# Modulation remainders on 128 rows instead of 17 in a four-layer transformer kernel

**Profiler page.** One profiled execution on the slowest core, in us unless ns is written; L12 is line 12 of the kernel. 1 busy time (PEld: TensorE's weight loads), 2 busy tenths in 40 slices (PEclk: granted clock), 3 DMA queues, 4 the chain that ended last, 5 costly groups with the idle time before them and its releaser, 6 DMA issues.

```text
span 398.8 us, 7741 instructions; the slowest of 8 cores (392.4 to 398.8 us)
## 1 busy us (share of the span) xinstructions
PE 297.8 (75%) x2480; PEld 211.3 (53%) x2480; DVE 153.9 (39%) x435; ACT 119.8 (30%) x282; POOL 49.9 (13%) x71
## 2 busy tenths in 40 slices
PE   0795799915497597995988697995975798489447
PEld 0634664504385376454765575554853575267235
DVE  3622720114653535115364442024545453635221
ACT  1021021412035513136145332153344245304321
POOL 2465000092401101001010000000010000000000
PEclk9995655675599979569699797577898599759758
DMA  4765000000000000000000000000000000000000
GB/s 90 201 168 155 21 2 0 2 1 0 1 2 2 2 0 2 1 2 2 0 2 3 2 0 2 0 2 2 0 2 2 0 2 3 0 2 16 2 0 15
DMA packets 6277, 7.09 MB, mean 18 GB/s; under 512 B 1168, under 2 KB 5080, under 8 KB 6240
## 3 DMA queue, kind: packets, MB, share of 16 engines
q1 hardware_dynamic: 5696, 6.31, 6.0%
q10 hardware_dynamic: 544, 0.30, 0.4%
HBM read 6.31 MB, written 0.29 MB: 17 GB/s over the span
## 4 chain that ended last, share of the span: by engine, by line
PE 56%; DVE 17%; issue 13%; ACT 5%; POOL 4%; DMA 2%; DVEq 1%; SPq 0%; ACTq 0%; POOLq 0%
PE E_bank L895 8%; PE E_bank L1026 7%; PE S_bank L949 7%; PE E_bank L1027 6%; PE S_bank L971 5%; POOL hn_pow L369 3%; PE E_bank L915 3%; PE E_bank L986 3%; PE E_bank L926 3%; PE E_bank L916 3%; DVE max_pad L731 3%; DMA gain<-in_g 2%; DVE x L766 2%; DVE stats L633 2%; DVE gated L763 2%
## 5 line engine op out<-in xcount | busy, mean ns | idle before, releaser
L731 DVE TENSOR_REDUCE max_pad<-S_bank 128x4 f32<-128x512 f32 x64 | 40.5, 684 | 40.0 <-PE S_bank L949 40.0
L361 POOL TENSOR_TENSOR rstd<-var,neg_half 128x1 f32<-128x1 f32 x32 | 17.6, 550 | 294.8 <-DVE var L647 247.5
L500 ACT ACTIVATE probs<-S_bank 128x512 f32<-128x512 f32 x64 | 34.5, 597 | 47.9 <-PE S_bank L971 47.9
L532 ACT ACTIVATE gelu<-E_bank 128x512 f32<-128x512 f32 (+1 forms) x24 | 12.6, 524 | 89.1 <-PE E_bank L1027 89.1
L1026 PE MATMUL E_bank<-h2T,w_h 128*128 128x256 f32 (+1 forms) x80 | 33.8, 514 | 1.1 <-DVE h2T L669 1.1
L926 PE MATMUL E_bank<-ident,qk_pad 128*128 128x128 f32 x96 | 17.6, 328 | 18.7 <-DVE qk_pad L699 17.1
L903 PE MATMUL E_bank<-ident,normed 128*16 128x128 f32 x32 | 10.9, 348 | 27.3 <-DVE normed L659 18.1
L1027 PE MATMUL E_bank<-h2T_rem,w_h_rem 128*128 128x256 f32 (+1 forms) x80 | 30.2, 468 | 0.0
L949 PE MATMUL S_bank<-kT,qT 32*128 32x128 f32 x512 | 29.1, 361 | 1.4 <-DVE max_pad L731 1.0
L971 PE MATMUL S_bank<-qT,kT 32*128 32x128 f32 x512 | 25.5, 323 | 4.8 <-DVE qT L739 4.8
L949 PEld LDWEIGHTS S_bank<-kT,qT 32*128 32x128 f32 x512 | 24.8, 256 | 7.0 <-issue 7.0
(11 more groups left out here) (115 smaller groups left out, 444.9 us busy)
## 6 DMA issues: line engine op xcount, KB each, us to landing
w_h<-in_h_w SPq DMA_DIRECT2D x4, 504.0 KB
w_ada<-in_ada SPq DMA_DIRECT2D x4, 432.0 KB
w_f<-in_f_w SPq DMA_DIRECT2D x4, 288.0 KB
x<-in_x ACTq DMA_DIRECT2D x2, 144.0 KB, 3.0
w_o<-in_o_w SPq DMA_DIRECT2D x4, 72.0 KB
out_x<-x SPq DMA_DIRECT2D x4, 72.0 KB, 2.2
w_h_rem<-in_h_w SPq DMA_DIRECT2D x4, 66.9 KB
w_ada_rem<-in_ada SPq DMA_DIRECT2D x4, 57.4 KB
```

Of the source, the lines that this page charges most:

```text
L500: eng.activation(probs[b][:, j, :], S_bank[j][:, :], ACT.Exp, scale=float(HD) ** -0.5)\
L731: eng.tensor_reduce(max_pad[b][:, :].rearrange("p (c r) -> p c r", c=CH)[:, :, j * ROWS + MAX_ROW], S_bank[j][:, :].rearrange("p (c k) -> ...
```

**Starting point.**

| | before |
|---|---|
| median of 3 runs | 399.23 us (397.28 to 399.54) |
| profiled execution, its time | 400.39 us |
| its span on the slowest core | 398.8 us (cores 392.4 to 398.8) |
| granted TensorE clock, slowest core | 0.772 of 2.4 GHz |
| TensorE matmul busy | 297.8 us, 75% |
| VectorE busy | 153.9 us, 39% |
| ScalarE busy | 119.8 us, 30% |
| GpSimd busy | 49.9 us, 13% |
| share of the chain that ended last | PE 56%, DVE 17%, issue 13%, ACT 5% |

**Computes.**

```python
def _L2_cond_ref(x, c, qkv_w, qkv_b, out_w, out_b, w1, b1, w2, b2, ada_w, ada_b):
    mods = (jax.nn.silu(c) @ ada_w + ada_b)[:, None, :]
    m0, m1, m2, m3, m4, m5 = jnp.split(mods, 6, axis=-1)
    y = _modulate(_layer_norm(x), m0, m1)
    x = x + m2 * _attention(y, qkv_w, qkv_b, out_w, out_b)
    y = _modulate(_layer_norm(x), m3, m4)
    y = jax.nn.gelu(y @ w1 + b1, approximate=True)
    x = x + m5 * (y @ w2 + b2)
    return x
```

**Change tried.**

`w_ada_rem` and `silu_rem` become 128 rows tall. The weights' 128 rows are cleared before the 17 are loaded over them, by VectorE for the first layer and by GpSimd for the others, and the loads wait for the clears. silu's vector is filled with 1.0 on all rows as before; its first 16 rows are then overwritten. Since `gates_of` takes the number of rows from the tile, and `shifts_of` the whole tile, both products use 128 rows. No other line changes.

```diff
-        w_ada_rem = [sb(f"w_ada_rem{l}", [REM + 1, 6 * DIM]) for l in range(LAYERS)]
+        w_ada_rem = [sb(f"w_ada_rem{l}", [128, 6 * DIM]) for l in range(LAYERS)]
...
-        silu_rem = sb("silu_rem", [REM + 1, SEQS])
+        silu_rem = sb("silu_rem", [128, SEQS])
...
                 eng.dma_start(w_ada[l][:, :], t[f"ada{l}"][0:128, :]).then_inc(setup[f"ada{l}"], 16)
-                eng.dma_start(w_ada_rem[l][:, :], t[f"ada{l}"][128:DIM + 1, :]).then_inc(setup[f"ada{l}"], 16)
+                if l:
+                    eng.wait_ge(setup["rows_clear"], 2 * l - 1)
+                else:
+                    eng.wait_ge(setup["ada_rows_clear"], 1)
+                eng.dma_start(w_ada_rem[l][0:REM + 1, :], t[f"ada{l}"][128:DIM + 1, :]).then_inc(setup[f"ada{l}"], 16)
...
             def load_main(l):
                 if l:
-                    eng.wait_ge(setup["rows_clear"], l)
+                    eng.wait_ge(setup["rows_clear"], 2 * l)
...
             def clear_weights():
                 for l in range(1, LAYERS):
+                    eng.memset(w_ada_rem[l][:, :], 0.0).then_inc(setup["rows_clear"], 1)
                     eng.memset(w_h_rem[l][:, :], 0.0).then_inc(setup["rows_clear"], 1)
...
                 eng.memset(silu_rem[:, :], 1.0).then_inc(setup["silu"], 1)
+                eng.memset(w_ada_rem[0][:, :], 0.0).then_inc(setup["ada_rows_clear"], 1)
                 eng.memset(w_h_rem[0][:, :], 0.0).then_inc(setup["first_rows_clear"], 1)
```

More of the change, by code:

```diff
@@ L184, in blocks_kernel @@
             "x0", "x1", "w_main0", "w_main1", "w_main2", "w_main3", "w_late0", "w_late1", "w_late2", "w_late3",
-            "rows_clear", "first_rows_clear", "o_rows_clear", "c", "ada0", "ada1", "ada2", "ada3",
+            "rows_clear", "first_rows_clear", "ada_rows_clear", "o_rows_clear", "c", "ada0", "ada1", "ada2", "ada3",
             "gain", "head_gain", "ident", "neg_half", "h1_ones", "h2_ones", "ones", "tables", "pads", "mixes", "same",
```

**Outcome.** New time over old: 0.942, so faster.

| | before | after |
|---|---|---|
| median | 399.38 us | 375.34 us (374.37 to 376.48, 4 runs) |
| ratio, with 95% interval | | 0.942 [0.937, 0.946] |
| profiled execution, its time | 400.39 us | 376.48 us |
| span of the slowest core | 398.8 us (core 7) | 374.9 us (core 6) |
| granted TensorE clock of that core | 0.772 | 0.818 |

The time fell by 24.0 us, more than the 15 us forecast; it lies 0.7 us under the low end of the range. The shift products are 8 pairs a layer, not the 16 of the kernel's description: there are 16 products, each recorded as two matmuls.

A forecast was written before the change was run, and what follows sets the result against it. TensorE's own stream was taken to set the pace, its gate blocks held at clock 0.50. From 399.2 us, minus 9 in the blocks, minus 7 behind them, plus 1 taken back, gave 384 us, with 8 chances in 10 for 376 to 395.

The forecast's parts named there:

- The clock rises inside the gate blocks, some four microseconds in: Gate blocks of layers 1 to 3: with full rows TensorE's clock should rise from 0.50 some four microseconds in.
- the feared case: Strongest opposing case: zero rows count for nothing, so the time is 400 us; within 1% had 0.09.
- The number of rows doesn't alter a matmul's own time: Gate products on TensorE: 17 and 128 rows take 1.32 and 1.33 us, so rows may alter only the clock.
- The gate blocks were to lose 9 us in all: Layers 1 to 3: the last 6 us of each gate block take 3 at the faster clock, saving 9 us.
- Behind the blocks 7 us less 1: Work behind each gate block starts fast, about 2.5 us a layer, 7 us in all, with 1 us taken back.
- the 1 us taken back for ScalarE and VectorE: Allowance of 1 us for places where ScalarE or VectorE then ends last and the clock falls again.
- the clock follows the occupied rows: TensorE's granted clock stays at 0.50 with 17-row or 32-row products and rises about four microseconds into 128-row ones.
- The clears cost nothing on the path: VectorE's clear takes 0.77 us while it waits for the condition vector; GpSimd's three lie ahead of work it waits for.
- The fear that the faster stream would let the clock fall where it had been full: Opposing case: the faster stream runs into waits and the clock falls, giving 400 us; within 1% had 0.09.

**Why the prediction was right in direction and too small.**

The main cause of the 24.0 us is the gate products of layers 1 to 3: with them alone put back to 17 rows the kernel took 394.9 us, with the shift products alone put back 380.2 us, against 375.3 after the change and 400 before. It acts in two ways, a stall that vanished and a clock that rises. With the remainder products at 65 rows one core had lost the stalls and its clock rose in no gate block; it took 388.4 us, against 396.7 for the median core before and 371.6 after. By that, an estimate from one core, the clock gave some 17 us and the stalls some 8. The forecast of 15 us was for the clock alone, so most of what it lacked is the stalls.

- The clock rises inside the gate blocks, some four microseconds in: right. Before, none of 24 blocks (8 cores, 3 layers) left 0.50, that is 1.2 GHz, although TensorE streamed without a pause in the records; after, all 24 reached 1.00, at 3.0 to 6.1 us from their start, 4.4 in the mean. So the feared case, in which rows of zeros count for nothing and the time stays at 400 us, did not come.
- "The number of rows doesn't alter a matmul's own time": this is the step that failed. The forecast compared the recorded lengths, 1.33 us for 128 rows and 1.32 for 17, but both stood in a stream that alternated heights, and both paid for it. From start to start a product took 1.25 us at 1.2 GHz in that stream and 0.96 once all had 128 rows (0.68 and 0.49 us at 2.4 GHz). At full clock the weight load of before began with its own product, both at 24.79 us of the trace; after the change one begins 0.24 us ahead of its product. With 64 rows the step was still 1.25 us and with 65 rows 0.96; with 17 rows kept and half the changes of height taken out by reordering, a block fell from 10.12 to 8.94 us at an unchanged clock.
- The Trainium skill, in "TensorEngine Tiling (Array Packing)", section Key Properties, says that changing the tiling mode drains the TensorE, and its section on configurations lists row modes of 32, 64 and 128 rows. The step between 64 and 65 rows agrees with that, and so does the one between equal and different heights, if a plain product of up to 64 rows counts as one in such a mode, which no run here shows by another means. In "TensorE: Matmul & The Clock Gate", Part 3, it says that LDWEIGHTS overlaps a running matmul only when the row groups differ; here the 128-row products overlapped their loads (24.56 us against a product at 24.80), and those of different heights did not, so the measurement decides against it as worded.
- The gate blocks were to lose 9 us in all: mis-sized. They went from 10.12 to 6.33 us on average, 3 x 3.79 = 11.4 us. By the block that stayed at 0.50 throughout with 65 rows (8.05 us), the lost stalls are 2.07 us of a block, 6.2 in three, and the clock 1.72, 5.2 in three, where the forecast had 9 for the clock: without the stalls the blocks are shorter, and the clock rose later than four microseconds in most of them.
- The shift products weren't in the sum: missed. They went from 4.41 to 3.58 us a layer on average over 8 cores, 2.5 us in three layers, most of it the same stall: layer 1's, all at 0.50 in both kernels, from 5.25 to 4.56 us.
- Behind the blocks 7 us less 1 were forecast: mis-sized. On core 7 the three stretches that hold a block lost 24.0 us; its gate blocks lost 11.4 and its shift products 2.3, which leaves 10.3, nearly all of it behind the blocks and 4 us over the forecast. So too much for the clock in the blocks and too little behind them nearly cancel, which is luck. Behind the blocks the products with the values, the second scores and the next query and key products all run at full clock from their start; from the end of layer 1's gate block to the first query product it took 5.83 us before and 3.98 after, at 0.50 and 1.00. No run shows how much of the 1 us taken back for ScalarE and VectorE was needed.
- The reading "the clock follows the occupied rows" was half of it. Rows count at an equal packing: 386.1 us with 65 rows and 376.3 with 96, the clock rising inside 9 and 24 of 24 blocks. The step from 64 to 65 rows counts at nearly equal rows: 397.3 us with 64 rows, none of 24, against 386.1 with 65. What changes there is the stalls, and with them the packing, so packing is the likely cause; that the clock follows the change of height itself is not excluded. The change gave both, and with 17 rows reordering alone (395.0 us) lifted the clock inside no block.
- The clears cost nothing on the path: right. VectorE's took 0.78 us from 1.35 us on; its next two clears ended at 3.46, and from there it waited for the condition vector until 5.42; the first shift product started at 9.65 us in the mean of the eight cores, 9.74 before. On core 7 it started at 10.63 against 9.73, and still its first group of scores began 0.3 us earlier than before.
- The fear that the faster stream would let the clock fall where it had been full: on core 7 it cost nothing, as every stretch between groups was as long as before or shorter. On core 6 one stretch without a block, from group 1 to 2, grew from 33.5 to 34.3 us.

What stays open is how much of the rise each of the two, rows and packing, would bring at 128 rows: a stream of 128-row products with gaps as long as the stalls was not tried. Such a run would also tell the packing from the change of height.

**What to carry to other kernels.**

Try a split whose halves both take over 64 rows, best 128, even if the second is mostly zeros: in these float32 products of 288 columns, alternating 128 with 17 or 64 rows cost some 0.3 us at each change at 1.2 GHz and 0.19 at 2.4. 65 rows were enough against the stall, but the clock rose in 9 of 24 blocks with 65 rows and in all with 96 or 128. Where padding isn't possible, run products of one height together. Read the distance between starts, not the recorded length, before calling two shapes equally fast; and read the granted clock behind a block too, since here almost as much was gained behind the gate blocks (10.3 us on one core) as in them (11.4).

**What the runs showed of the hardware.**

- The height of neighbours, and not of the product itself, sets whether its weight load is hidden: two 17-row products in a row take 2.22 us together at 1.2 GHz, one with the stall and one without (1.26 + 0.96), as two 128-row products do. The step lies between 64 rows (1.25 us) and 65 rows (0.96 us).
- A TensorE that the profile shows as fully busy can stay at 1.2 GHz: ten microseconds without a pause didn't lift the granted clock from 0.50 in any of 24 blocks when every other product had 17 or 64 rows.
- Rows whose weights are zeros count for the clock: 17 rows of weights with 79 or 111 rows of zeros below lifted it in all 24 blocks, the 17 alone in none. Whether they count as much as filled rows was not measured.
